# Exchanging partition halves by transfers inside SBUF instead of by ScalarE copies, in an attention kernel

### What does this kernel compute?

```python
x = x + attn_a(layernorm(x))   # 16 heads of 8, q and k rotated
x = x + ffn(layernorm(x))
x = x + attn_b(layernorm(x))   # 16 heads of 8, no rotation
x = x + ffn(layernorm(x))

def _rope(x):                  # D = 8
    x1, x2 = (x[..., :D // 2], x[..., D // 2:])
    return jnp.concatenate([x1 * cos - x2 * sin, x2 * cos + x1 * sin], axis=-1)
```

### What does the change do?

The two halves of the unrotated queries and keys are exchanged by two transfers from `qk_raw` to `qk_swap` in SBUF, where ScalarE wrote `qk_swap` in four copies from PSUM. The transfers form a new job `swaps` of the DMA queue, behind `rows` and ahead of `parts`, which changes places with `rows`. The keys' product and copy are at slot 7, not 8. The rounded part is a ScalarE copy of `qk` at slot 0 of the next step; GpSimd computed it by a second addition.

```diff
-PE_AT = {"x1T": 1, "xnT": 1, "q": 4, "mrow": 5, "k": 8, "z": 9, "y0": 12, "y1": 13, "v": 15}
-ACT_AT = {"x1T": 1, "xnT": 2, "o_sb": 3, "mrow": 5, "xn_0": 12, "xn_1": 13, "v": 15}
+PE_AT = {"x1T": 1, "xnT": 1, "q": 4, "mrow": 5, "k": 7, "z": 9, "y0": 12, "y1": 13, "v": 15}
+ACT_AT = {"high": 0, "x1T": 1, "xnT": 2, "o_sb": 3, "mrow": 5, "xn_0": 12, "xn_1": 13, "v": 15}
...
-QK_OUT_AT = [{(0, 0): 4, (0, 1): 6, (0, 2): 7, (1, 0): 8, (1, 1): 9, (1, 2): 10},
-             {(0, 0): 4, (0, 1): 6, (1, 0): 8, (1, 1): 10}]
+QK_OUT_AT = [{(0, 0): 4, (1, 0): 7}, {(0, 0): 4, (0, 1): 6, (1, 0): 8, (1, 1): 10}]
...
-SP_ORDER = ["stacks", "sums", "parts", "rows", "reciprocals"]
+SP_ORDER = ["stacks", "sums", "rows", "swaps", "parts", "reciprocals"]
...
+                if job == "swaps" and n.has(5) and not n.second(5):
+
+                    reach_all(sp, n, (k_ok, 1, 6, 0), (rope_ok, 1, 5, 0))
+                    for to, of in ((slice(0, 64), slice(64, 128)), (slice(64, 128), slice(0, 64))):
+                        sp.dma_start(qk_swap[to], qk_raw[of]).then_inc(swap_in, 16)
...
                     else:
-                        reach(pool, rope_ok, n, 1, 5)
+                        reach(pool, high_ok, n, 1, 5)
...
                     nc.gpsimd.tensor_tensor(qk_cos[:, :, :], qk_raw[:, :, :], cos_t, ALU.mult)
+                    reach(pool, swap_in, n, 32, 6)
                     nc.gpsimd.tensor_tensor(qk_swap[:, :, :], qk_swap[:, :, :], sin_t, ALU.mult).then_inc(rope_a, 1)
                     reach(pool, rope_a, n, 1, 6)
-                    nc.gpsimd.tensor_tensor(qk[:, n.ring(5, 2)], qk_cos[:, :, :], qk_swap[:, :, :], ALU.add)
-
-                    reach(pool, parts_out, n, PARTS_OUT, 4)
-                    nc.gpsimd.tensor_tensor(part[:, n.ring(5, 2), :, 0], qk_cos[:, :, :], qk_swap[:, :, :], ALU.add
+                    nc.gpsimd.tensor_tensor(qk[:, n.ring(5, 2)], qk_cos[:, :, :], qk_swap[:, :, :], ALU.add
                                             ).then_inc(rope_ok, 1)
...
-                if lot == 0:
-                    return nc.scalar.activation(qk_raw[:, w], src, ACT.Identity, bias=cols[0][:, w:w + 1])
-                to, of = (slice(0, 64), slice(64, 128)) if lot == 1 else (slice(64, 128), slice(0, 64))
-                return nc.scalar.activation(qk_swap[to, w], src[of], ACT.Identity, bias=cols[0][of, w:w + 1])
+                return nc.scalar.activation(qk_raw[:, w], src, ACT.Identity, bias=cols[0][:, w:w + 1])
...
+                    if h == ACT_AT["high"] and n.has(4) and not n.second(4):
+
+                        reach(act, rope_ok, n, 1, 5)
+                        reach(act, parts_out, n, PARTS_OUT, 3)
+                        nc.scalar.activation(part[:, n.ring(4, 2), :, 0], qk[:, n.ring(4, 2)], ACT.Copy
+                                             ).then_inc(high_ok, 1)
```

More of the change, by code:

```diff
@@ L222, in build @@
         q_ps, k_ps, q_ok, k_ok = sem("q_ps"), sem("k_ps"), sem("q_ok"), sem("k_ok")
-        rope_a, rope_ok = sem("rope_a"), sem("rope_ok")
+        rope_a, rope_ok, swap_in, high_ok = sem("rope_a"), sem("rope_ok"), sem("swap_in"), sem("high_ok")
         rest_ok, parts_ok = sem("rest_ok"), sem("parts_ok")
```

### What does the profiler show before the change?

How to read it: one execution, slowest core, us unless ns; L and a number is a source line. 1 busy time by engine, 2 the same in 40 slices (tenths; PEclk the granted TensorE clock), 3 DMA queues, 4 the chain that set the end, 5 groups by cost and what they waited for, 6 DMA issues and landing times.

```text
span 1026.2 us, 30856 instructions
## 1 busy us (share of the span) xinstructions
PE 975.5 (95%) x9612; PEld 632.0 (62%) x9612; DVE 828.6 (81%) x1818; ACT 847.2 (83%) x1858; POOL 731.7 (71%) x997
## 2 busy tenths in 40 slices
PE   3699999999999999999999999999999999999994
PEld 1355666666666666666666666666666666666552
DVE  6787888888888888888888888888888888887842
ACT  4379889989988988988888888888888888887781
POOL 6977988999898898897566556655665566556343
PEclk9989999999999999999999999999999999999996
DMA  3555555555654655655565565556555655565311
GB/s 105 151 140 147 141 138 166 147 152 142 166 152 139 167 130 147 166 159 147 150 165 148 146 164 162 156 148 162 150 153 143 172 161 153 143 161 156 94 52 49
DMA packets 145263, 148.61 MB, mean 145 GB/s; under 512 B 26867, under 2 KB 127347, under 8 KB 135971
## 3 DMA queue, kind: packets, MB, share of 16 engines
q1 hardware_dynamic: 145178, 147.56, 52.2%
HBM read 110.82 MB, written 34.64 MB: 142 GB/s over the span
## 4 chain that ended last, share of the span: by engine, by line
PE 80%; DVE 8%; DMA 4%; issue 3%; SPq 2%; POOL 2%; ACT 1%; DVEq 0%; POOLq 0%; ACTq 0%
PE ps_pv L754 23%; PE ps_mx L741 21%; PE ps_st L726 20%; DVE mx L634 6%; PE ps_small L799 3%; PE ps_small L813 3%; PE ps_small L805 3%; PE ps_small L785 2%; DMA rs<-o_sb 2%; PE ps_small L782 2%; PE ps_small L771 2%; PE ps_small L792 1%; SPq L343 1%; DMA qs<-mrow 1%; DVE stat L600 1%
## 5 line engine op out<-in xcount | busy, mean ns | idle before, releaser
L634 DVE TENSOR_REDUCE mx<-ps_mx 128x2 f32<-128x512 f32 x1024 | 681.9, 683 | 148.7 <-PE ps_mx L741 137.9
L512 ACT ACTIVATE pt<-ps_st 128x512 f32<-128x512 f32 x1024 | 593.2, 598 | 119.2 <-PE ps_st L726 112.3
L741 PE MATMUL ps_mx<-ks,qs 100*128 100x256 bf16 x2048 | 399.2, 276 | 14.6 <-DVE mx L634 4.7
L726 PE MATMUL ps_st<-qs,ks 102*128 102x256 bf16 x2048 | 393.0, 274 | 1.2 <-ACT pt L512 0.7
L754 PE MATMUL ps_pv<-pt,vpad 128*32 128x256 f32 x4096 | 274.1, 385 | 0.8 <-ACT pt L512 0.5
L726 PEld LDWEIGHTS ps_st<-qs,ks 102*128 102x128 bf16 x2048 | 176.6, 97 | 130.0 <-issue 61.9
L741 PEld LDWEIGHTS ps_mx<-ks,qs 100*128 100x128 bf16 x2048 | 180.6, 99 | 100.2 <-DVE mx L634 61.3
L456 POOL TENSOR_TENSOR x1b<-x,pack_rows 128x256 f32<-128x256 f32 x64 | 46.6, 728 | 195.1 <-DVE x L659 160.7
L754 PEld LDWEIGHTS ps_pv<-pt,vpad 128*32 128x32 f32 x4096 | 107.0, 109 | 98.8 <-issue 40.9
L430 POOL TENSOR_TENSOR ctxw<-o_sb,rb 128x512 f32<-128x512 f32 x64 | 81.4, 1272 | 15.7 <-DMA rb<-scale_dram 15.7
L406 POOL TENSOR_TENSOR part<-rest,part 128x512 bf16<-128x512 f32 x64 | 74.2, 1159 | 5.0
(11 more groups left out here) (77 smaller groups left out, 1013.2 us busy)
## 6 DMA issues: line engine op xcount, KB each, us to landing
qs<-q_dram SPq DMA_DIRECT2D x63, 576.0 KB
ks<-k_dram SPq DMA_DIRECT2D x189, 192.0 KB
rb<-scale_dram SPq DMA_DIRECT2D x128, 128.0 KB
q_dram<-part SPq DMA_DIRECT2D x64, 192.0 KB
k_dram<-part SPq DMA_DIRECT2D x192, 64.0 KB
xa<-in_x SPq DMA_DIRECT2D x16, 256.0 KB, 2.9
xr<-in_x SPq DMA_DIRECT2D x16, 256.0 KB, 3.4
rs<-o_sb SPq DMA_DIRECT2D x256, 4.0 KB
```

The costliest lines, as they stand in the source:

```text
L512: nc.scalar.activation(pt[:, u, h % 4], ps_st[:, ST_BANK[h]], ACT.Exp, scale=float(D) ** -0.5).then_inc(exp_ok, 1)
L634: nc.vector.tensor_reduce(mx[:, n.ring(2, 2), :, h], ps_mx[:, h % 2], AX, ALU.max, negate=True).then_inc(mx_ok, 1)
L726: last = mm(ps_st[:, ST_BANK[h], s], ks[0:KALL, r, h, s * 128:s * 128 + 128], qs[0:KALL, r, h, :], start=True, stop=True)
L741: last = mm(ps_mx[:, h % 2, i], qs[0:KMAX, r, h, i * 128:i * 128 + 128], ks[0:KMAX, r, h, :], start=True, stop=True)
```

### What were the times without the change?

| | before |
|---|---|
| time, median of 3 | 1031.23 us |
| time of the profiled execution | 1028.05 us |
| its span | 1026.2 us |
| PE (TensorE matmul) busy | 975.5 us, 95% |
| PEld (weight load) busy | 632.0 us, 62% |
| DVE (VectorE) busy | 828.6 us, 81% |
| ACT (ScalarE) busy | 847.2 us, 83% |
| POOL (GpSimd) busy | 731.7 us, 71% |
| share of the chain that ended last: PE | 80% |
| ACT copies to `qk_swap` (line 502) | 128, 60.1 us busy |
| DMA loads of `xr`, 256 KB each | 16, landing 3.4 us after issue |
| mean traffic of the DMA queues | 145 GB/s |

### What was expected?

TensorE was taken to bound the turns below 32, where 0.34 us a turn of short stalls would go, 11 us in all, with nothing gained in the second half. It predicted 1020 us, range 1010 to 1030.

### What happened to the run time?

Run time went up by 2.8%.

| | before | after |
|---|---|---|
| median time | 1030.01 us (1028.01 to 1033.21, 4 runs) | 1059.96 us (1055.65 to 1061.69, 4 runs) |
| time of the profiled execution, its span | 1028.05, 1026.2 us | 1058.72, 1056.9 us |
| ACT busy | 847.2 us | 800.6 us |
| POOL busy | 731.7 us | 691.1 us |
| the chain's share on PE / on DMA / on the queue's issue (SPq) | 80% / 4% / 2% | 35% / 27% / 18% |

The ratio of after to before is 1.0282, 95% interval 1.0259 to 1.0305: slower by 30 us. The engines did lose the work that the change takes from them. ScalarE's busy time fell by 46.6 us; the four copies that went (60.1 us) less the rounded copies that came (20.2 us) are 39.9 of them, 1.25 a turn over 32 turns. GpSimd's fell by 40.6 us, 1.27 a turn. TensorE's granted clock is 0.988 of full speed over the span in both.

A forecast was written before the change was run, and what follows sets the result against it.

The forecast's parts named there:

- TensorE bounds the loop, and the first half could reach the second's pace: Turns below 32: TensorE busy 95%; 15.12 us a turn against 14.74 later; 0.34 a turn counted as gain, 11 us.
- ScalarE has 1.3 us less a turn, GpSimd 1.27: First half, 32 turns: four ScalarE copies of 0.47 us go, one of about 0.6 comes; GpSimd loses one 1.27 us addition.
- The halves are there near 312 us, and there are some 2 us to spare until the rounded copy waits: Turn shown: keys' copy ends near 308.5, transfers land in 3.4 us; some 2 us more before slot 0's copy waits.
- The cost is the landing of two transfers: First half: the cost is two transfers inside SBUF, 128 KB each, on the same queue, expected to land in time.
- The reordered queue gives the second half nothing: Second half of the loop: the new order of the queue's jobs was claimed to give nothing there.
- The strongest way to the other side: Swaps land after 314.5; slot 0's copy holds exponentials 0.6 us a turn, 19 us less 11 saved: 1039 us; slower 0.11.

### Why was the prediction wrong?

The forecast was 1020 us, 10 faster, in a range of 1010 to 1030; measured were 1059.96 against 1030.01. **The main cause is the two transfers of the exchange inside SBUF: with ScalarE's four copies back in their place and the rest of the change kept, the kernel took 1030.24 us.** GpSimd and ScalarE wait for their landing in a loop that is longer than a turn had been, their issues fill the in-order DMA queue, and their bytes cost as much again. In the account below, the rounded copy is ScalarE's new copy at slot 0, the start of the next step.

- *TensorE bounds the loop, and the first half could reach the second's pace.* Right for the kernel before, and the relief is real: with the rounded copy on ScalarE, GpSimd's addition gone and the keys a slot sooner, but no transfers, the first half took 14.94 us a turn, against 15.14 with only the queue's order changed. By the medians that is 7 us of the 11 forecast, with ScalarE's four copies still in place; the profiled runs show 2.6 us of it in each half. What taking the four copies away would have added was never seen alone.
- *ScalarE has 1.3 us less a turn, GpSimd 1.27.* Right: the lines concerned lost 39.9 us on ScalarE, 1.25 a turn, and GpSimd's busy time fell by 40.6 us, 1.27 a turn. It was time on engines that did not set the pace.
- *The halves are there near 312 us, and there are some 2 us to spare until the rounded copy waits.* This step failed, and with the next two it makes up the loss. The sum put 3.4 us from the end of the keys' copy to the halves; in the turn read it was 6.2 us (306.72 to 312.91). A transfer took a median of 4.0 us from issue to landing, it was issued 1.3 us after the keys' copy ended, as the queue was still issuing rows, and the second was issued 0.6 us behind the first. GpSimd waited for the halves 59.0 us in 21 turns and ScalarE's rounded copy for GpSimd 24.0 us, 1.14 a turn. The slack was counted from one turn of the old kernel; but the rounded copy, the `xnT` copy behind it, the queries' and keys' products, the transfer and the rotation form a closed loop of 15.61 us in the turn read, where a turn had taken 15.12. With GpSimd taking the previous turn's halves (the rotation is then computed with another turn's), and so without the wait, 10 us of the 30 were gone (1049.47 us). With the rounded copy a slot later, at slot 1, it was still in the loop, and the kernel took 1054.77 us.
- *The cost is the landing of two transfers.* The issue time was left out of the sum, a term put at nothing. The queue issues all transfers, in order; before, it waited 26.7 us in 330 for the reciprocals, 1.2 a turn, and two more issues take 1.17. With neither wait nor bytes (the previous turn's halves taken, 64 bytes of a partition moved), only the two issues, the kernel took 1038.76 us, 8 us more than without them, and the reciprocal started 9.21 us behind the output copy, not 8.18. The full bytes add another 10 (1049.47). The route that the waits show is: sums later, reciprocal later, and the maxima behind it on VectorE.
- *The reordered queue gives the second half nothing.* Wrong. The kernel before with only the queue's row jobs ahead of its part stores took 1037.12 us, against 1028.98 measured beside it, its second half 15.00 us a turn in place of 14.74. VectorE's waits for the sums went from 2.5 to 16.9 us in 330. The row loads of 256 KB landed in 5.3 and 4.3 us, not 3.6 and 2.9; that it is they that delay the sums is likely and not shown apart. With the part stores first again in the changed kernel it took 1048.51 us, 11.5 us less.
- *The strongest way to the other side* was the swaps landing late, so that the rounded copy holds the exponentials 0.6 us a turn, 1039 us. It named the right hold at half its size, 1.14 us a turn, and put down only the hold, with the whole saving still deducted. The queue's time, the bytes and the order came on top.

The account in rounded ratios: order +8 us, relief of the engines -7, empty issues +8, bytes +10, wait for the landing +10. These are the steps from one kernel to the next between before and after, so that they add up to 29 us says nothing for the split. The pieces are differences of medians of 3 to 10 us, each with an uncertainty of some 3 to 5 us, and came from different chips; that the wait and the bytes each are worth 0.9% to 1.0% with or without the other is measured; the split is no finer than that. What stays open is how the bytes cost: only sizes of 4 and 128 KB were run, and no run tells a late landing of the stacks from one of the sums. With the full transfers issued from ScalarE, and so off the other queue, the kernel took 1057.95 us: the wait for the halves stayed, and ScalarE's own issues took some 1.4 us a turn.

### What carries over to other kernels?

Count an in-order DMA queue as an engine: add up its issues over a turn and see what it still waits for; here that was 1.2 us a turn, and two more transfers of 0.6 us each together cost 8 us in 32 turns even when they carried next to nothing. When a copy on an engine is replaced by a transfer, the price is the landing, 3 to 5 us here, and whether that is slack is read from the loop from one turn's result back to its next input, not from when the consumer was last seen to start. The order of jobs in a queue counts too, also for jobs that nobody seems to wait for: row jobs ahead of part stores cost 8 us here, by way of small transfers issued before both.

### What did the runs show of the hardware?

- A transfer of 4 KB inside SBUF landed 3.6 us after issue, one of 128 KB 4.0 us, in the same place behind the stacks: nearly all of the time does not come from its own bytes. "DMA: Bandwidth & Descriptors" of the Trainium skill says under "Rules for kernel authors" that below 64 KB mostly overhead is paid; the number for 4 KB agrees, and here it held for 128 KB too.
- The same 128 KB took 2.9, 4.0 or 4.8 us to land according to what was issued around it, and the same 256 KB row load 2.9 or 4.3 us by the order of the queue alone.
- A change behind a transfer in the queue's order can make that transfer late: the sums are issued ahead of rows and parts in both orders, and the wait for them grew from 2.5 to 16.9 us. Of the 0.86 us by which the reciprocal came later behind the output copy, 0.3 were a later issue of the sums and 0.6 lay between their last issue and the reciprocal.
